# Per-image dynamic 3x3 convolution on eight cores: low-part products in array quarters, statistics summed in fewer products, table constants in the second transfer

## The chip, the cores and the metric

One Trainium2 chip, all 8 cores, each with its own four of the 32 images and no exchange between cores. The metric is device time in microseconds of the slowest core. Three runs of the kernel before took 106.36, 117.74 and 105.46 us. Engines: TensorE (PE in the rows, its weight loads PEld), VectorE (DVE), ScalarE (ACT), GpSimd (POOL) and the SyncE queue (SP), which issues every DMA here.

## The reference

Per image, x has 256 channels of 48x48 float32. What is computed:

```
xn   = groupnorm(x, 32 groups, eps 1e-5)
f    = relu(Wc @ xn + bc)                      # 64 channels
gk   = relu(Wc @ mean(xn) + bc) x Wkk + bkk    # 64 x 3 x 3
sk   = relu(Wc @ blockmax16(xn) + bc)          # 64 x 3 x 3, maxima of 16x16 blocks
dynW = relu(Wck . (gk, sk) + bck)              # 64 x 64 x 3 x 3, one set per image
y    = conv3x3(f, dynW) + b_ad
out  = x + Wf @ y + bf                         # 256 channels
```

## The kernel before, in words

Each of a core's four images n (0 to 3) is held in SBUF as two halves t of 128 lanes. Rows are split by parity: lanes 0 to 63 of `f` hold the even image rows, lanes 64 to 127 the odd ones. The 24 row pairs are cut into three chunks c of 8, so a chunk is 384 columns.

Stages of an image: the group statistics (`group_means`, `group_squares`, each a set of 64x64 float32 products against `gsum`), `normalise` (five VectorE steps, the last writes `wcn_t`, the scaled weights), `project` (one chunk of `f`, float32), `project_shift`, `project_both` or `transpose_features` (block maxima through the same weights), the dynamic weights, the convolution and the output. Images 0 and 1 make the dynamic weights with TensorE from a table `row_table` (`row_tables` on GpSimd, used by `dynamic_weights`); images 2 and 3 make them on VectorE (`gain_part`, `weight_sums`).

The convolution is done in float16 with both factors split into a high and a low part. `conv_tap` and `conv_first` take the taps whose rows are on the lanes already (128x128 products, three per kind: high x high, low weights, low features). `conv_second` takes the remaining taps from `even_stack` and `odd_stack`, copies made by DMA that hold the high features on one half of the lanes and the low features on the other: six pairs of 128x64 products a chunk, three pairs with `dyn_hi`, three with `dyn_lo`; one product of a pair writes the output lanes 0 to 63, the other 64 to 127. `unit(n, c, t)` is one third of one output half: two 64-row float32 products into two banks, which VectorE then adds to X (or ScalarE evacuates to `held` and GpSimd adds, for the three units in `BY_ACT`).

The order on every engine is written out by hand, one call per step, and each engine takes its steps strictly in that order; semaphores do the rest. A bank of PSUM is taken with `take`, which waits for its last reader. Ahead of the first data TensorE runs `keep_warm` products of zeros: 41 before `group_means(0)`, 3 before `group_squares(0)`, 7 before `project(0, 2)`. The constants come in two transfers: `const_in` first, then image 0, then `late_in`. Half 1 of image 0 comes in three pieces, so that VectorE's `strip_stats` can begin early.

Of the kernel before, what the change touches and what calls it, by code (L numbers as in the profile page):

```python
# [36 lines left out]
ACT = mybir.ActivationFunctionType  # L37
# [65 lines left out]
PIECES = 3  # L103

WARM = (41, 3)
# [7 lines left out]
    "row_slots": 2 * TAPSLOTS,  # L113
    "row_weights": CM,
# [4 lines left out]
    "bf": HALVES,  # L119
}  # L120


def build(nc, x, consts, out):
    N = x.shape[0]
    ctx = ExitStack()
    with ctx:
# [9 lines left out]
        def part(name):  # L136
# [6 lines left out]
        row_slots = part("row_slots").rearrange("p (h s) -> p h s", h=PAR)  # L143
# [19 lines left out]
        norm = sb("norm", [P, N, 5])  # L163
# [6 lines left out]
        row_table = sb("row_table", [TABLE_ROWS, PAR, TAPSLOTS, CM])  # L170
# [16 lines left out]
        pieces = [sem(f"piece_{k}") for k in range(PIECES - 1)] + [loaded[0][1]]  # L187
# [18 lines left out]
        neg_ready = sem("neg_ready")  # L206
        spread_ready = sem("spread_ready")
# [44 lines left out]
        UNITS = [(0, 1, 1), (0, 0, 0), (0, 0, 1), (1, 0, 0), (1, 0, 1), (0, 2, 0), (0, 2, 1), (0, 1, 0),  # L252
                 (1, 2, 0), (2, 2, 1), (1, 2, 1), (2, 1, 1), (2, 2, 0), (1, 1, 1), (1, 1, 0), (2, 1, 0),
                 (2, 0, 0), (2, 0, 1), (3, 2, 0), (3, 2, 1), (3, 0, 0), (3, 0, 1), (3, 1, 1), (3, 1, 0)]
        IN_F_PAIR = [(0, 1, 1), (1, 0, 0), (0, 2, 0), (1, 2, 0), (1, 2, 1), (2, 1, 1), (1, 1, 1), (2, 1, 0),
                     (2, 0, 0), (3, 2, 0), (3, 0, 0), (3, 1, 1)]
        BY_ACT = [(0, 1, 1), (1, 0, 0), (2, 1, 1)]
        BY_ROWS = [0, 1]
        DYN_BANK = {(0, 0): 6, (0, 1): 7, (1, 0): 3, (1, 1): 4}
# [6 lines left out]
        def rows_of(n, t, c):  # L266

            rows = X[:, n, t, :].rearrange("p (r s w) -> p s r w", s=PAR, w=SIDE)
            return rows[:, :, CROWS * c:CROWS * (c + 1), :]

# [22 lines left out]
        def half(d, n, b):  # L293

            return d[:, n].rearrange("p k s o -> p (k s o)")[:, HALF_SLOTS * CM * b:HALF_SLOTS * CM * (b + 1)]

# [36 lines left out]
        def _(sp):  # L333
# [30 lines left out]
            for s, sem_in in enumerate(pieces):  # L364
                rows = slice(PIX // PIECES * s, PIX // PIECES * (s + 1))
                sp.dma_start(X[:, 0, 1, rows], xd[0, :, 1, rows]).then_inc(sem_in, 16)  # L366
# [4 lines left out]
            load(2, 1)  # L371
            stack_low(0)
            stack_high(0)
            load(3, 0)
            load(3, 1)
            stack_high(1)
            stack_low(1)
            stack_high(2)
            store(0, 0)
            stack_low(2)  # L380
            store(1, 0)
            store(0, 2)
            store(0, 1)
            stack_high(3)
            stack_low(3)
            store(1, 2)
            store(2, 2)
            store(1, 1)
# [3 lines left out]
            store_unit(3, 2, 1)  # L392
            store_unit(3, 0, 0)
            store_unit(3, 0, 1)
            store_unit(3, 1, 1)
            store_unit(3, 1, 0)
# [3 lines left out]
        def _(pool):  # L400
# [9 lines left out]
            def row_tables():  # L410

                pool.wait_ge(const_in, 16)
# [7 lines left out]
                nc.gpsimd.tensor_tensor(row_table[:],  # L420
                                        row_weights[0:TABLE_ROWS].unsqueeze(1).unsqueeze(1).to_broadcast(shape),
                                        row_slots[0:TABLE_ROWS].unsqueeze(3).to_broadcast(shape), ALU.mult) \
                    .then_inc(row_table_ready, 1)

            def kernel_weights():
# [8 lines left out]
                    .then_inc(gain_tables, 1)  # L434
                shape = [P, TAPSLOTS, CM]
# [13 lines left out]
            def weight_sums(n):  # L449
# [5 lines left out]
                s = pooled[:, n].rearrange("p (s k) -> p k s", k=K).unsqueeze(3).to_broadcast(shape)  # L455
# [3 lines left out]
                nc.gpsimd.tensor_tensor(a, a, b, ALU.add).then_inc(dyn_sum[n], 1)  # L459
# [8 lines left out]
            def weights_low(n):  # L468
# [3 lines left out]
                nc.gpsimd.tensor_tensor(dyn_lo[:, n].rearrange("p k s o -> p (k s) o"), dyn_b[:, gains(n) - 1],  # L472
# [14 lines left out]
            output_weights()  # L487
            f_low(1)
            add_held(1, 0, 0)
            add_held(0, 1, 1)  # L490
            f_low(3)
            add_held(2, 1, 1)

        @block.scalar
        def _(act):
# [28 lines left out]
            def spread_square(n):  # L524
# [3 lines left out]
                                     scale=-1.0).then_inc(neg_ready, 1)  # L528
                act.wait_ge(neg_ready, n + 1)
# [3 lines left out]
            def deviation(n):  # L533

                if n == 0:
                    act.wait_ge(pads_zero, 3)
                act.wait_ge(squares_mm, n + 1)
                nc.scalar.activation(norm[:, n, 4:5], group_variance(n), ACT.Sqrt, bias=eps[:]).then_inc(std_ready, 1)
# [57 lines left out]
            def weights_high(n):  # L596

                act.wait_ge(dyn_sum[n], 1)
                nc.scalar.activation(dyn_hi[:, n].rearrange("p k s o -> p (k s) o"), dyn_a[:, gains(n) - 1], ACT.Relu) \
                    .then_inc(dyn_hi_ready[n], 1)  # L600

            def weights_full(n):

                act.wait_ge(dyn_sum[n], 1)
                nc.scalar.activation(dyn_b[:, gains(n) - 1], dyn_a[:, gains(n) - 1], ACT.Relu).then_inc(dyn_relu, 1)
# [25 lines left out]
            output_bias()  # L631
            own_mean(1, 0)
            own_variance(1, 0)
            bias(0)
            f_high_chunk(2)
            half_high(0, 0)
            f_high_chunk(1)
            f_high_chunk(0)
            f_full(0)
            spread_square(1)  # L640
            own_mean(2, 0)
            deviation(1)
# [683 lines left out]
```

## Time and profile before

| what | us |
|---|---|
| median of three runs | 106.36 |
| lowest run | 105.46 |
| the profiled execution's own time | 104.74 |
| its span on the slowest core (core 2) | 102.2 |
| spans of the other cores | 100.4 to 101.8 |
| TensorE busy on core 2 | 92.3 (91%) |
| VectorE, ScalarE, GpSimd busy | 75.5, 50.9, 22.9 |

The span runs from the first to the last instruction of a core; the execution's own time is 2.5 us longer. Busy shares are averages over the whole span: from 19 us on TensorE hardly ever stands still, before that the kernel waits for data, statistics and constants.

### The profile page before, as it was taken

To read this page: it belongs to the slowest core of one execution; us is meant where nothing else is said; L and a number is where in the kernel's file an instruction comes from. 1 tells how busy PE (TensorE), PEld (TensorE's weight loads), DVE (VectorE), ACT (ScalarE), POOL (GpSimd) and SP (SyncE) were. 2 spreads that over 40 slices of the span, in tenths; PEclk is the share of its full clock that TensorE was granted. 3 is DMA by queue.
4 is the path that set the end of the run, shared out by engine and by line. 5 is a ranking of instruction groups with operands and counts; after the bars stand their busy time and mean duration, and the time that the engine had idled before them with its cause. 6 is when DMAs were issued, how large, how long until landed. Compare 5 with 4: busy or idle time off the path is not lost.

```text
span 101.8 us, 1847 instructions; the slowest of 8 cores (100.4 to 102.2 us)
## 1 busy us (share of the span) xinstructions
PE 92.3 (91%) x667; PEld 46.8 (46%) x667; DVE 75.5 (74%) x141; ACT 50.9 (50%) x79; POOL 22.9 (23%) x29
## 2 busy tenths in 40 slices
PE   0499989999999999999999999999999999999830
PEld 0434547353565466545435466345463445544210
DVE  0487986999869998884999988993098824738780
ACT  5003954987999999576999904208314001000100
POOL 7404999500000004400000093000803300000000
PEclk9999999999999999859999999999999999999997
DMA  2999999999139997240003958880558675474765
GB/s 57 242 250 298 328 373 304 351 321 355 76 72 254 358 380 240 62 114 6 0 0 67 357 157 308 308 315 2 136 134 311 267 284 218 165 306 157 304 267 202
DMA packets 6327, 22.16 MB, mean 218 GB/s; under 512 B 688, under 2 KB 944, under 8 KB 5424
## 3 DMA queue, kind: packets, MB, share of 16 engines
q1 hardware_dynamic: 6320, 22.07, 64.8%
q8 instruction: 5, 0.08, 0.3%
q14 instruction: 2, 0.02, 0.0%
HBM read 9.86 MB, written 9.44 MB: 189 GB/s over the span
## 4 chain that ended last, share of the span: by engine, by line
PE 76%; DMA 11%; DVE 6%; issue 2%; SPq 2%; DVEq 1%; ACT 0%; ACTq 0%
PE ps L1146 18%; PE ps L1103 17%; PE ps L1068 15%; PE ps L1130 12%; DMA X<-x 11%; PE ps L1116 3%; PE ps L1058 3%; DVE X L859 2%; DVE feats L751 2%; PE ps L1001 2%; PE ps L1004 2%; PE ps L989 1%; PE ps L1016 1%; DVE strips L734 1%; SPq L366 1%
## 5 line engine op out<-in xcount | busy, mean ns | idle before, releaser
L859 DVE SCALAR_TENSOR_TENSOR X<-ps,out_bias,X 128x384 f32<-128x384 f32 x42 | 23.3, 612 | 13.9 <-PE ps L1146 13.7
L1146 PE MATMUL ps<-Y,const 64*128 64x384 f32 x96 | 20.1, 525 | 1.0 <-DVE X L859 0.7
L1068 PE MATMUL ps<-X,wcn_t 128*64 128x384 f32 x96 | 17.0, 491 | 0.2
L507 ACT ACTIVATE unused<-X 128x2304 bf16<-128x2304 f32 x6 | 12.7, 2119 | 7.3 <-DMA X<-x 7.2
L610 ACT ACTIVATE Y<-ps 128x384 f32<-128x384 f32 x7 | 3.4, 487 | 22.6 <-PE ps L1130 22.6
L751 DVE TENSOR_REDUCE feats<-X 128x6 f32<-128x1536 f32 x8 | 13.8, 1746 | 0.5 <-DMA X<-x 0.5
L516 ACT ACTIVATE unused<-X,shift 128x2304 bf16<-128x2304 f32 x6 | 13.3, 2210 | 0.1
L1146 PEld LDWEIGHTS ps<-Y,const 64*128 64x128 f32 x96 | 8.4, 190 | 9.7 <-issue 8.4
L954 PE MATMUL ps<-f_hi 128*32 128x448 f16 x51 | 11.9, 395 | 0.0
L465 POOL TENSOR_TENSOR f_lo<-f,f_hi 128x1152 f16<-128x1152 f32 x2 | 4.5, 2226 | 30.1 <-ACT f L593 30.1
L1068 PEld LDWEIGHTS ps<-X,wcn_t 128*64 128x64 f32 x96 | 6.7, 137 | 7.8 <-issue 6.2
L481 POOL TENSOR_TENSOR X<-X,held 128x768 f32<-128x768 f32 x3 | 5.4, 1811 | 20.6 <-ACT held L623 20.6
L1103 PE MATMUL ps<-f_lo,dyn_hi 128*128 128x384 f16 x36 | 8.2, 344 | 0.0
L1130 PE MATMUL ps<-even_stack,dyn_hi 128*64 128x384 f16 x36 | 8.0, 332 | 0.0
L1130 PE MATMUL ps<-odd_stack,dyn_hi 128*64 128x384 f16 x36 | 8.0, 332 | 0.0
L1130 PE MATMUL ps<-odd_stack,dyn_lo 128*64 128x384 f16 x36 | 7.9, 328 | 0.0
L1130 PE MATMUL ps<-even_stack,dyn_lo 128*64 128x384 f16 x36 | 7.9, 328 | 0.0
L954 PEld LDWEIGHTS ps<-f_hi 128*32 128x32 f16 x51 | 5.2, 107 | 5.5 <-issue 2.2
L757 DVE TENSOR_REDUCE feats<-X 128x3 f32<-128x768 f32 x8 | 7.2, 937 | 0.0
L1103 PE MATMUL ps<-f_hi,dyn_lo 128*128 128x384 f16 x27 | 6.3, 349 | 0.0
L734 DVE BATCH_NORM_STATS2 strips<-X 128x6 f32<-128x384 f32 x12 | 5.8, 541 | 0.4 <-DMA X<-x 0.4
L1103 PE MATMUL ps<-f_hi,dyn_hi 128*128 128x384 f16 x27 | 5.9, 343 | 0.0
(109 smaller groups left out, 123.7 us busy)
## 6 DMA issues: line engine op xcount, KB each, us to landing
X<-x SPq DMA_DIRECT2D x7, 1152.0 KB, 12.7
out<-X SPq DMA_DIRECT2D x9, 768.0 KB, 4.2
out<-X SPq DMA_DIRECT2D x6, 384.0 KB, 2.4
X<-x SPq DMA_DIRECT2D x3, 384.0 KB, 9.9
even_stack<-f_lo SPq DMA_DIRECT2D x4, 169.0 KB, 2.7
odd_stack<-f_lo SPq DMA_DIRECT2D x4, 169.0 KB, 3.0
even_stack<-f_hi SPq DMA_DIRECT2D x4, 169.0 KB, 2.9
odd_stack<-f_hi SPq DMA_DIRECT2D x4, 169.0 KB, 3.0
```

What stands on the lines that cost most here:

```text
L481: nc.gpsimd.tensor_tensor(X[:, n, t, at], X[:, n, t, at], held[:, k % 2], ALU.add) \
L507: nc.scalar.activation(unused[:], X[:, n, t, :], ACT.Identity, scale=1.0 / PIX, accum_out=feats[:, n, t, MEAN:MEAN + 1]).then_inc(act_mean, 1)
L516: nc.scalar.activation(unused[:], X[:, n, t, :], ACT.Square, scale=1.0 / SIDE, bias=shift[:, n, t:t + 1], accum_out=feats[:, n, t, VAR:VAR ...
L734: nc.vector.bn_stats(strips[:, n, k, :], X[:, n, 1, STRIP * k:STRIP * (k + 1)]) \
L751: nc.vector.tensor_reduce(found[:, 0:K:K - 1], blocks[:, 0:K:K - 1], AX.XY, ALU.max).then_inc(maxima[n], 1)
L757: nc.vector.tensor_reduce(found[:, 1], blocks[:, 1], AX.XY, ALU.max).then_inc(maxima[n], 1)
L859: ins = nc.vector.scalar_tensor_tensor(out=rows, in0=ps[:, bank + q, 0:CPIX].rearrange("p (r w) -> p r w", w=SIDE), scalar=out_bias[:, t:t ...
L954: nc.tensor.matmul(ps[0:CM // 2, bank, 0:BANK - CM], zeros, f_hi[:, LAST, 0:1, 0:CM // 2].to_broadcast([P, (BANK - CM) // (CM // 2), CM // ...
L1068: mm = nc.tensor.matmul(ps[CM * h:CM * (h + 1), F_BANK + c, 0:CPIX], wcn_t[:, n, t, :], rows_of(n, t, c)[:, h], start=(t == 0), stop=(t == ...
L1103: nc.tensor.matmul(ps[:, conv_bank(n, c), 0:CPIX], w[:, n, kx, 0:2, :].rearrange("p s o -> p (s o)"), f[:, n, r:r + CROWS, kx:kx + SIDE], ...
L1130: mm = nc.tensor.matmul(ps[rows, conv_bank(n, c), 0:CPIX], w[:, n, kx, slot, :], f[:, n, r + CROWS * c:r + CROWS * (c + 1), kx:kx + SIDE], ...
L1146: nc.tensor.matmul(ps[:, bank + q, 0:CPIX], wft[lanes, t, :], Y[lanes, n, CPIX * c:CPIX * (c + 1)], start=True, stop=True).then_inc(out_mm, 1)
```

## The change

Six things are changed. (1) The products of `dyn_lo` in `conv_second` are taken out for four pairs of chunks (`PAIRS`) and done by `conv_low`: each product is 64 rows by 64 columns and uses the high features alone, straight from `f_hi`. For the four products of a tap to lie in four different quarters of the array, images 1 and 3 (`EXCHANGED`) have their output lanes swapped; that needs a second `row_table` with its slots in reverse. (2) The inner variance is summed by the same products as the means (two columns in place of one), ScalarE keeps it with eps in `norm[5]`, and `group_squares` holds the spread alone. (3) `row_slots` and `row_weights` move from the first transfer of constants to the second, and `row_tables` waits for `late_in`. (4) Half 1 of image 0 comes in four pieces (2, 2, 1 and 1 strips). (5) On GpSimd the three table operations of `kernel_weights` wait for `wcn_ready`. (6) All five orders are new: `keep_warm` has 37, 4 and 5 products, no unit goes by ScalarE and GpSimd, and GpSimd makes `f_low` of all images (before: of 1 and 3).

```diff
-PIECES = 3
-WARM = (41, 3)
+PIECE_STRIPS = ((0, 2), (2, 4), (4, 5), (5, 6))
+WARM = (37, 4)
 CONST_COLS = {
...
-    "row_slots": 2 * TAPSLOTS,
-    "row_weights": CM,
     "group_sum": CM,
...
+    "row_slots": 4 * TAPSLOTS,
+    "row_weights": CM,
...
-        BY_ACT = [(0, 1, 1), (1, 0, 0), (2, 1, 1)]
+        BY_ACT = []
+        PAIRS = [((0, 0), (1, 0)), ((1, 2), (2, 2)), ((1, 1), (2, 1)), ((2, 0), (3, 2))]
+        EXCHANGED = (1, 3)
...
             def row_tables():
-                pool.wait_ge(const_in, 16)
+                pool.wait_ge(late_in, 16)
...
-                nc.gpsimd.tensor_tensor(row_table[:],
...
+                for exchanged in range(2):
+                    nc.gpsimd.tensor_tensor(row_table[:, exchanged],
...
             def kernel_weights():
...
+                pool.wait_ge(wcn_ready, 1)
...
             def spread_square(n):
...
+                nc.scalar.activation(norm[:, n, 5:6], group_variance(n), ACT.Identity, bias=eps[:]).then_inc(inner_ready, 1)
...
             def group_squares(n):
...
-                        nc.tensor.matmul(group_variance(n)[lanes], gsum[lanes, :], feats[lanes, n, t, VAR:VAR + 1],
-                                         start=(t == 0), stop=False)
-                    for t in range(HALVES):
-                        mm = nc.tensor.matmul(group_variance(n)[lanes], gsum[lanes, :], spread[lanes, n, t:t + 1],
-                                              start=False, stop=(t == HALVES - 1))
+                        mm = nc.tensor.matmul(group_spread(n)[lanes], gsum[lanes, :], spread[lanes, n, t:t + 1],
+                                              start=(t == 0), stop=(t == HALVES - 1))
...
+            def conv_low(pair):
+                for n, _ in pair:
+                    low_weights(n)
+                for kx in range(K):
+                    for n, c in pair:
+                        for part, r, slot in ((0, 2, 3), (1, 0, 2)):
+                            rows = slice(CM * part, CM * (part + 1))
+                            nc.tensor.matmul(ps[out_lanes(n, part), conv_bank(n, c), 0:CPIX],
+                                             dyn_lo[rows, n, kx, place(n, slot), :],
+                                             f_hi[rows, n, r + CROWS * c:r + CROWS * (c + 1), kx:kx + SIDE],
+                                             start=False, stop=False)
```

VectorE's steps around the first `normalise` (the five rows from RECIPROCAL to `wcn_t`), before:

```order
L734 BN_STATS strips<-X 128x6 x6
L738 BN_AGGR feats<-strips 128x2
L757 TENSOR_REDUCE feats<-X 128x3 x2
L778 RECIPROCAL norm<-norm 128x1
L780 TENSOR_SCALAR norm<-ps,norm 128x1
L781 TENSOR_SCALAR norm<-norm 128x1
L783 TENSOR_SCALAR norm<-norm 128x1
L785 TENSOR_SCALAR wcn_t<-const,norm 128x128
L751 TENSOR_REDUCE feats<-X 128x2x3 x2
```

and now:

```order
L769 BN_STATS strips<-X 128x6 x6
L773 BN_AGGR feats<-strips 128x2
L792 TENSOR_REDUCE feats<-X 128x3
L786 TENSOR_REDUCE feats<-X 128x2x3
L813 RECIPROCAL norm<-norm 128x1
L815 TENSOR_SCALAR norm<-ps,norm 128x1
L816 TENSOR_SCALAR norm<-norm 128x1
L818 TENSOR_SCALAR norm<-norm 128x1
L820 TENSOR_SCALAR wcn_t<-const,norm 128x128
L792 TENSOR_REDUCE feats<-X 128x3
```

The large reduction of half 1 (128x2x3) stands ahead of `normalise(0)` now, a small one (128x3) behind it.

GpSimd from its first table on, with what each step waits for, before:

```order
L414 TENSOR_SCALAR const<-const,bnd 10x24 [waits bounds_ready,const_in]
L416 TENSOR_SCALAR const<-const,bnd 12x64
L420 TENSOR_TENSOR row_table<-const 12x1536 [waits row_scale]
L429 TENSOR_SCALAR const<-const,bnd 128x12 [waits bounds_ready,const_in]
L438 TENSOR_TENSOR per_gain<-const 128x768
```

and now:

```order
L450 TENSOR_SCALAR const<-const,bnd 10x48 [waits bounds_ready,late_in]
L452 TENSOR_SCALAR const<-const,bnd 12x64
L457 TENSOR_TENSOR row_table<-const 12x1536 [waits row_scale]
L457 TENSOR_TENSOR row_table<-const 12x1536
L466 TENSOR_SCALAR const<-const,bnd 128x12 [waits bounds_ready,const_in]
L476 TENSOR_TENSOR per_gain<-const 128x768 [waits wcn_ready]
```

The tables of rows begin at the second transfer of constants, there are two of them, and nothing stands between them.

TensorE around the low products of chunk 0 of images 0 and 1, before and now (`spread` is `group_squares`, L1184 is `conv_low`):

```order
L1130 MATMUL ps<-odd_stack,dyn_hi 64x384
L1130 MATMUL ps<-even_stack,dyn_lo 64x384
L1130 MATMUL ps<-odd_stack,dyn_lo 64x384
L1130 MATMUL ps<-even_stack,dyn_lo 64x384
L1130 MATMUL ps<-odd_stack,dyn_lo 64x384
```

```order
L1040 MATMUL ps<-spread,const 64x1 x3
L1184 MATMUL ps<-f_hi,dyn_lo 64x384 [waits half_lo_1_0,half_lo_1_1,half_lo_0_1,half_lo_0_0]
L1184 MATMUL ps<-f_hi,dyn_lo 64x384 x11
L1200 MATMUL ps<-Y,const 128x384 [waits half_lo_1_0,y_ready_0_2,half_lo_1_1,bias_known,out_weights]
```

Six pairs with `dyn_lo` per pair of chunks have become twelve products in three groups of four, in one block ahead of the two `conv_second`, whose pairs with `dyn_lo` are gone.

## Rows read from the trace of the kernel before

**Rows 1.** Span and mean clock of the slowest core.
```profile
core 2: 102.2 us, clock 0.981
```

**Rows 2.** The page, busy time in 40 slices of the slowest core: TensorE.
```profile
PE   0499989999999999999999999999999999999830
```

**Rows 3.** Chain of waits, slowest core: start, duration, what.
```profile
53.72 0.33 PE ps L989 x8
...
60.52 0.32 PE ps L1001 x4
...
60.90 0.03 PE ps L1001
...
61.34 2.10 PE ps L1130 x24
63.43 1.49 PE ps L1146 x8
...
91.06 1.11 PE ps L1130 x12
```

**Rows 4.** Timeline of VectorE, slowest core, first 20 us: start, duration.
```profile
9.05 0.16 DVE L728 RECIPROCAL bnd<-bnd 128x1 f32<-128x1 f32 x1
9.49 1.75 DVE L751 TENSOR_REDUCE feats<-X 128x6 f32<-128x1536 f32 x1 [0.28 <-DMA X<-x]
11.16 3.03 DVE L734 BATCH_NORM_STATS2 strips<-X 128x6 f32<-128x384 f32 x6
...
14.46 1.75 DVE L757 TENSOR_REDUCE feats<-X 128x3 f32<-128x768 f32 x2
17.57 0.16 DVE L778 RECIPROCAL norm<-norm 128x1 f32<-128x1 f32 x1 [1.36 <-ACT norm L538]
...
18.33 0.85 DVE L785 TENSOR_SCALAR wcn_t<-const,norm 128x128 f32<-128x128 f32 x1
```

**Rows 5.** Timeline of GpSimd, slowest core.
```profile
9.41 0.34 POOL L414 TENSOR_SCALAR const<-const,bnd 10x24 f32<-10x24 f32 x1 [5.74 <-DVE bnd L728]
...
10.24 2.78 POOL L420 TENSOR_TENSOR row_table<-const 12x1536 f32<-12x1536 f32 x1
...
17.55 1.54 POOL L441 TENSOR_TENSOR beside<-beside,const 128x768 f32<-128x768 f32 x1
```

**Rows 6.** Timeline of core 7: GpSimd and VectorE at the same moment.
```profile
17.54 1.55 POOL L441 TENSOR_TENSOR beside<-beside,const 128x768 f32<-128x768 f32 x1
17.62 1.54 DVE L785 TENSOR_SCALAR wcn_t<-const,norm 128x128 f32<-128x128 f32 x1
```

**Rows 7.** Second transfer of constants (L367): its issue on core 2, then issue to landing.
```profile
3.44 0.73 SPq L367 DMA_DIRECT2D const<-consts  x1
...
const<-consts SPq DMA_DIRECT2D x1, 161.5 KB, 10.3
```

**Rows 8.** The same for core 4, and its VectorE behind the strips.
```profile
3.56 0.71 SPq L367 DMA_DIRECT2D const<-consts  x1
...
DMA to landing us min/median/max: 9.4/9.4/9.4
...
14.00 1.75 DVE L757 TENSOR_REDUCE feats<-X 128x3 f32<-128x768 f32 x2
```

**Rows 9.** Timeline of TensorE, slowest core: the first chunk of `project`.
```profile
19.23 1.51 PE L1068 MATMUL ps<-X,wcn_t 128*64 128x384 f32 x8
```

**Rows 10.** `wcn_t` (ns min/median/max), then a group by shape: busy us, mean ns.
```profile
L785 DVE TENSOR_SCALAR wcn_t<-const,norm x4: 345/346/850, 18.3 to 63.9; 128x128 f32<-128x128 f32 x4
...
L1146 PE MATMUL ps<-Y,const 64*128 64x384 f32 x96 | 20.6, 537 | 1.0 <-DVE X L859 0.7 <-ACT held L623 0.2
```

**Rows 11.** Weight loads of the first `keep_warm`, slowest core.
```profile
9.10 0.15 PEld L954 LDWEIGHTS ps<-f_hi 128*32 128x32 f16 x1 [0.22 <-issue]
9.47 5.41 PEld L954 LDWEIGHTS ps<-f_hi 128*32 128x32 f16 x29 [0.22 <-issue]
```

**Rows 12.** Core 4 from 45 to 57 us: length, busy time of each engine, granted clock.
```profile
45.00:57.00 12.00, 11.86 (x88) 5.69 (x84) 11.71 (x19) 11.78 (x19) 0.10 (x1) 1.00 0.28 91
```

More of the change, by code:

```diff
@@ L186, in build @@
         loaded = [[sem(f"loaded_{n}_{t}") for t in range(HALVES)] for n in range(N)]
-        pieces = [sem(f"piece_{k}") for k in range(PIECES - 1)] + [loaded[0][1]]
+        pieces = [sem(f"piece_{k}") for k in range(len(PIECE_STRIPS) - 1)] + [loaded[0][1]]
         stacked = [sem(f"stacked_{n}") for n in range(N)]
@@ L295, in half, with exchanged, place, out_lanes @@
             return d[:, n].rearrange("p k s o -> p (k s o)")[:, HALF_SLOTS * CM * b:HALF_SLOTS * CM * (b + 1)]
+        def exchanged(n):
+            return n in EXCHANGED
+        def place(n, slot):
+            return SLOTS - 1 - slot if exchanged(n) else slot
+        def out_lanes(n, part):
+            part ^= exchanged(n)
+            return slice(CM * part, CM * (part + 1))
+        def by_place(n, table):
+            return table[:, :, ::-1] if exchanged(n) else table
+        def summed(n):
+            return (dyn_b if exchanged(n) else dyn_a)[:, gains(n) - 1]
+        def full_weights(n):
+            return (dyn_a if exchanged(n) else dyn_b)[:, gains(n) - 1]
         def gains(n):
@@ L362, in _ @@
             load(0, 0)
-            for s, sem_in in enumerate(pieces):
-                rows = slice(PIX // PIECES * s, PIX // PIECES * (s + 1))
+            for (k0, k1), sem_in in zip(PIECE_STRIPS, pieces):
+                rows = slice(STRIP * k0, STRIP * k1)
                 sp.dma_start(X[:, 0, 1, rows], xd[0, :, 1, rows]).then_inc(sem_in, 16)
@@ L1126, in conv_second @@
                 low_weights(n)
-                for w in (dyn_hi, dyn_lo):
+                paired = [chunk for pair in PAIRS for chunk in pair]
+                weights = (dyn_hi,) if (n, c) in paired else (dyn_hi, dyn_lo)
+                for w in weights:
                     for kx in range(K):
-                        for rows, f, r, slot in ((slice(0, CM), even_stack, 2, 3), (slice(CM, P), odd_stack, 0, 2)):
-                            mm = nc.tensor.matmul(ps[rows, conv_bank(n, c), 0:CPIX], w[:, n, kx, slot, :],
+                        for part, f, r, slot in ((0, even_stack, 2, 3), (1, odd_stack, 0, 2)):
+                            mm = nc.tensor.matmul(ps[out_lanes(n, part), conv_bank(n, c), 0:CPIX],
+                                                  w[:, n, kx, place(n, slot), :],
                                                   f[:, n, r + CROWS * c:r + CROWS * (c + 1), kx:kx + SIDE],
-                                                  start=False, stop=(w is dyn_lo and kx == K - 1))
+                                                  start=False, stop=(w is weights[-1] and kx == K - 1))
                 mm.then_inc(conv_mm[n][c], 1)
+            def conv_low(pair):
[9 more added lines that the diff above has]
+                                             start=False, stop=False)
             def unit(n, c, t):
@@ L1244, in _ @@
             conv_first(2, 0, 0)
+            conv_first(3, 2, 0)
+            conv_first(2, 0, 1)
             conv_first(3, 2, 2)
+            conv_first(2, 0, 2)
             conv_first(3, 2, 1)
-            conv_first(2, 0, 2)
-            conv_first(2, 0, 1)
+            unit(2, 2, 1)
             unit(2, 1, 0)
+            conv_low(PAIRS[3])
+            conv_second(3, 2)
             conv_second(2, 0)
-            conv_second(3, 2)
-            unit(2, 0, 0)
+            unit(2, 1, 1)
             unit(2, 0, 1)
@@ L1297, in on_lanes @@
         return np.concatenate([a, np.zeros((P - len(a), a.shape[1]))], 0).astype(np.float32)
-    slot_taps = [[K * rows[s] + kx for kx in range(K) for s in range(SLOTS)] for rows in (EVEN_ROWS, ODD_ROWS)]
+    slot_taps = [[K * rows[s] + kx for kx in range(K) for s in order] for order in (range(SLOTS), range(SLOTS)[::-1])
+                 for rows in (EVEN_ROWS, ODD_ROWS)]
     groups = np.kron(np.eye(CM * HALVES // GROUP), np.ones((GROUP // HALVES,) * 2))
```

315 lines of the change are left out of this document (161 added, 154 removed).

## The prediction

> **What bounds the kernel now.** I read the spans first: the slowest core takes 102.2 us with a mean clock of 0.981 [rows 1]. Next the slices: from the eighth on TensorE is busy nine tenths or more [rows 2]. So there are two stages. Up to 19.23 us, where the first chunk of `project` starts [rows 9], the kernel waits for data, statistics and the scaled weights; behind that point it is bound by TensorE's own work, and whatever shortens that work shortens the kernel, as long as VectorE and ScalarE keep up. I call the start of that first chunk T0. The chain of waits shows the same behind T0: TensorE's lines one after another [rows 3]. Ahead of T0 the interesting place is 18.33, where VectorE writes `wcn_t` and takes 0.85 us, while the median of the four is 0.346 [rows 4, 10]. GpSimd's `beside` of 17.55 ends at 19.09, and `wcn_t`, begun at 18.33, ends at 19.18 [rows 4, 5]. On core 7 `wcn_t` begins 0.08 us behind the start of the same GpSimd instruction, takes 1.54 us and ends 0.07 behind its end [rows 6]. The reader should see that VectorE stood still until GpSimd was through.
>
> **The change, part by part.** Everything is reckoned on core 2 of the profiled execution (span 102.2, own time 104.74).
>
> *Low products in quarters.* Twelve records of `conv_second` take 1.11 us alone and twenty-four take 2.10, so twelve cost 0.99, a pair 0.165, and a change of product shape about 0.12 [rows 3]. A pair of chunks has six pairs with `dyn_lo`, 0.99 us; now it has three groups of four. If four run side by side at 0.165, that is 0.50, and four pairs of chunks save 1.98. If only two run side by side it is 0.99 and nothing is saved; if none do, 1.98, and 3.96 are lost. For two at a time both directions are shown: the pairs of `conv_second` split the output lanes, and the eight float32 records of two units, which split the rows, take 1.49 us, 0.19 each, although one lasts 0.54 [rows 3, 10]. Could four small products be issued in 0.165? Small products follow each other at 0.03 [rows 3], four in 0.12. I take the full saving, **-1.98**, nearest to the rows of either direction.
>
> *Statistics.* A `group_squares` takes from 60.52 to 61.34, 0.82 us, and a `group_means`, with half as many products, 0.33 [rows 3]. It now has as few as the latter: 0.49 less for images 1 to 3, **-1.47**. The means' second column streams nothing worth naming. ScalarE's added step delays the spread by some 0.2 us, behind which TensorE has convolution products in the new order for three images, and one more warm product for the first.
>
> *Shapes, waits and cover behind T0.* Walking the new orders with the durations of the trace, I count some 4 more changes of shape, at 0.12 is **+0.5**. New short waits: both units of chunk (0,0) wait for ScalarE, which evacuates it behind the variance of image 3 (about 0.4), a unit of chunk (1,2) waits for VectorE behind `weight_sums(3)` (0.2), some tenths elsewhere; waits of nearly the same size that stand in the old order go. I set **+0.2** for the difference. VectorE loses two `f_low` and gets three units, a half of `dyn_hi` and a feature row, nearly 2 us net; GpSimd loses the held additions and gets two `f_low`, of which the products need the result several us later. SyncE's queue puts `load(3, 0)` ahead of the first stacks and three stores ahead of the stacks of image 2; by my walk the stacks still land more than a microsecond before their products. I cost these at nothing; the cover is TensorE's own work, and it is thin: VectorE is busy 11.71 of 12 us there [rows 12]. Sum behind T0: -1.98 - 1.47 + 0.5 + 0.2 = -2.75, rounded to **-2.8**.
>
> *Ahead of T0.* Four warm products less (0.19 each by twenty-nine loads in 5.41 us [rows 11]) let the means start 0.7 earlier, and the shorter squares gain 0.5. Neither shows, because VectorE now does the large reduction before `normalise(0)`: from 14.46, one small (0.87) and one large (1.67, from 9.49 to 11.16) end at 17.00, and `wcn_t` begins 0.76 behind the first step [rows 4], at **17.79**. The smaller first constants (44 KB less ahead of image 0) and the finer pieces may take 0.1 or 0.2 off; on core 2 the strips hardly wait for data now, so the finer pieces are worth nothing there. Were `wcn_t` to run in 0.35, T0 would be 18.2, **-1.0**.
>
> GpSimd decides. The second constants land at 3.44 + 10.3 = 13.74 [rows 7]; 12 KB more in front of their end are 0.04 us at the rate of the slices. GpSimd starts 0.2 behind its release (VectorE's bounds end at 9.21) and the table 0.83 behind that [rows 4, 5], a table takes 2.78: the first runs from 14.81 to **17.59**, the second from there to 20.37. `wcn_t` is ready to start at 17.6 to 17.8, just behind the start of the second table. On core 4 the same sum gives 12.96 + 3.85 = 16.81 for GpSimd and 14.00 + 3.33 = 17.33 for VectorE [rows 8]: inside the second table by half a microsecond. If the table holds VectorE as `beside` did, `wcn_t` ends at 20.45 and T0 is 20.5: **+1.2**. No large VectorE step of this kind coincides with `row_table` in the trace, so that a table on 12 lanes holds it is not shown; ends: -1.0 and +1.2, and I take +1.2, because both are the same operation at the same rate per element (2.78 for 1536, 1.54 for 768 [rows 5]). The Trainium skill (SBUF — State Buffer, Who interferes with whom) says that a GpSimd instruction that starts first keeps the shared port pair for its whole length from a VectorE instruction in a two-port mode. By it the number of lanes is no matter, and `wcn_t` would start at 20.37 whenever it misses the gap.
>
> **Forecast: the second table holds `wcn_t`.** 104.74 + 1.2 - 2.8 = 103.1 on the profile's footing. The two runs of the before that lie together (105.46 and 106.36, mean 105.9) stand 1.2 above the profiled execution, so I forecast a timed median of **104.3 us**. Chance 0.5.
>
> **Rivals.**
> - *The table does not hold it.* The few lanes take no part in the conflict, or `wcn_t` slips in ahead of the second table. 104.74 - 1.0 - 2.8 = 100.9, timed 102.1. For it: the margin on core 2 is 0.2 us, and core 7 may come before the gap. Against it: the slowest core sets the time, and most need not be lucky. Chance 0.3.
> - *The wait cools TensorE.* The place is T0: after its last warm product at about 17.2 TensorE stands for 3.3 us. In its first microseconds after standing until 4.37 its weight loads come every 0.37 us up to 9.47 and every 0.19 from there [rows 11]: the lower clock level, 1.2 GHz, and then 2.4. If the wait brings the lower level back for as long again (5.1 us from 4.37 to 9.47, doing 2.55 us of work), it costs 2.55: 105.7, timed 106.9, against 104.74 and 105.9, slower than before. It decides at a wait somewhere between none, as T0 stands now, and the 4.4 us of the start. Chance 0.09.
> - *Quarters do not run four at once.* 103.1 + 1.98 = 105.1, timed 106.3. Each direction alone is in the trace, four at once is not. The Trainium skill (TensorEngine Tiling (Array Packing), Gotcha 1: PSUM Pressure) says that different row tiles cannot access one PSUM bank at the same time. Here the two parts of a chunk are different row halves and go to one bank, on different lanes; taken to the letter, it would put them one behind the other, and the saving of 1.98 would be none. Chance 0.05.
> - *VectorE becomes the bound.* Its nearly 2 us of added work lie between its `half_low(1, 1)` and the weights of image 3, where by my walk it never stands still and TensorE's waits have 0.1 to 0.9 us to spare. With TensorE 2.8 us faster, it would give back up to three quarters of those 2 us, 1.5: 104.6, timed 105.8. Chance 0.06.
>
> **Numbers.** The median before, 106.36, and its like are compared at 2%, about what a measurement of this kernel can tell from no change, 2.1 us. The forecast case (1.5% below the two runs' mean, 1.9% below the median) is faster by over 2% in nearly 4 of 10 cases, the rival without the hold nearly always, the three others hardly ever: 0.19 + 0.28 = 0.47. Slower by over 2% needs the cooled clock and more: 0.07. The rest is 0.46. The range reaches from the second case with its small gains (102.1 less 0.9) to just past the case of 106.3: 101.2 to 106.4. The forecast case alone spans 103.3 to 105.3.
>
> **What would show it.** The length of the first `wcn_t` (2 to 2.7 us and an end together with GpSimd's second table, or 0.35), T0 at 20.5 or 18.2; four records of `conv_low` per 0.165 us; `group_squares` at 0.33; the weight loads' spacing behind T0; TensorE's idle time by releaser from T0 + 20 to T0 + 54. I am wrong if the constants land at another time, if GpSimd's table leaves VectorE alone, or if ScalarE's and VectorE's steps come late where I gave them nothing.

## The result, and the profile after

The changed kernel takes **108.77 us** in the median of four runs (108.49 to 109.46); the kernel before took 106.13 beside it (105.46 to 117.74). The ratio of the comparable runs is 1.029, 95% interval 1.019 to 1.039: slower by 2 to 4%. The forecast of 104.3 us (101.2 to 106.4) missed it in size and in sign. In some executions one die shows a lower clock and runs longer; every ratio here and below leaves those out, while the medians take all runs. The profiled execution's own time is 108.49, its span 106.7 on core 7, which takes the place of core 2 [rows 1].

The page of the changed kernel: busy us, then busy tenths in 40 slices, then the chain's shares.

```profile
PE 90.5 (85%) x630; PEld 43.4 (41%) x630; DVE 81.3 (76%) x147; ACT 47.6 (45%) x75; POOL 25.1 (24%) x29
...
PE   0199999199999999999999999798299999999710
...
PEclk9999999958999999999999999999759999999995
...
PE 75%; DVE 13%; DMA 3%; issue 3%; DVEq 1%; ACT 0%
```

TensorE has 37 products less (630) and is busy 1.9 us less than on core 2 of the kernel before, which had 92.5 (the 92.3 of the table above, and [rows 2], are of core 1, nearly the same). So the change did its work. But against [rows 2] there are two holes, in the eighth slice and in the twenty-ninth. The granted clock is low in slices 9 and 10, behind the first, and in slices 29 and 30, with and behind the second. The chain was TensorE's alone from 20.9 to 95.8 us on core 2 before; VectorE now has 13% of the span in it, where it had 4%.

**The first hole** was foreseen. Timeline of core 7 of the changed kernel, GpSimd, VectorE and TensorE (L457 is `row_table`, L820 `wcn_t`, L1104 `project`):

```profile
15.50 5.47 POOL L457 TENSOR_TENSOR row_table<-const 12x1536 f32<-12x1536 f32 x2
18.47 2.58 DVE L820 TENSOR_SCALAR wcn_t<-const,norm 128x128 f32<-128x128 f32 x1
21.10 2.33 PE L1104 MATMUL ps<-X,wcn_t 128*64 128x384 f32 x8 [2.23 <-DVE wcn_t L820]
27.29 1.51 PE L1104 MATMUL ps<-X,wcn_t 128*64 128x384 f32 x8
```

`wcn_t` ends at 21.05, the two tables at 20.97: VectorE stood until GpSimd was through, as in [rows 6]. T0 is 21.10 here, forecast 20.5. The chunk that took 1.51 [rows 9] takes 2.33. On core 4 `wcn_t` slips in between the tables:

```profile
17.68 0.36 DVE L820 TENSOR_SCALAR wcn_t<-const,norm 128x128 f32<-128x128 f32 x1
18.09 1.51 PE L1104 MATMUL ps<-X,wcn_t 128*64 128x384 f32 x8 [0.29 <-DVE wcn_t L820]
22.75 1.51 PE L1104 MATMUL ps<-X,wcn_t 128*64 128x384 f32 x8
```

From the first chunk to the third it is 4.66 us here and 6.19 on core 7, and TensorE waits for nothing in between on either: 1.5 us of the first hole is slow clock, not waiting. Yet core 4, with an early T0 and a full clock there, still spans 102.5.

**The second hole** was not foreseen, and all cores have it. Core 7 again (L503 is `f_low(3)`, L848 and L851 the two steps of `weight_sums(3)`, L894 and L1200 VectorE's and TensorE's parts of `unit`, L1052 `project_both(3)`):

```profile
68.69 0.41 PE L1052 MATMUL ps<-feats,wcn_t 128*64 128x12 f32 x8 [0.75 <-DVE feats L792]
...
71.40 0.95 DVE L848 TENSOR_TENSOR dyn_b<-const,pooled 128x768 f32<-128x768 f32 x1
72.02 2.42 POOL L503 TENSOR_TENSOR f_lo<-f,f_hi 128x1152 f16<-128x1152 f32 x1 [10.60 <-ACT f L632]
...
72.38 2.87 DVE L851 TENSOR_TENSOR dyn_b<-dyn_a,dyn_b 128x768 f32<-128x768 f32 x1
75.28 2.19 DVE L894 SCALAR_TENSOR_TENSOR X<-ps,out_bias,X 128x384 f32<-128x384 f32 x4
...
76.68 1.65 PE L1200 MATMUL ps<-Y,const 64*128 64x384 f32 x4 [2.31 <-DVE X L894]
```

The step L851 takes 2.87 us; the same step for image 2 took 0.96. GpSimd's `f_low(3)` began 0.36 us ahead of it and ends at 74.44; VectorE's step ends 0.81 later, less than the 0.96 that it takes alone. So it did next to nothing before GpSimd was through. The unit behind it in VectorE's order is late, TensorE waits 2.31 us for it, and then runs its four products in 1.65 instead of 0.92. The granted clock by stretches, core 7 (length, TensorE's busy time, clock, then DMA):

```profile
20.00:25.00 5.00, 3.90 (x20) 0.67 0.99 334
25.00:30.00 5.00, 5.00 (x42) 0.99 1.03 320
70.00:75.00 5.00, 4.36 (x34) 1.00 0.32 73
75.00:80.00 5.00, 3.32 (x16) 0.66 0.28 69
80.00:85.00 5.00, 4.94 (x30) 1.00 0.40 158
```

On this core both holes are followed by some 3 us at the lower level (1.2 GHz) in a stretch of five, a mean of two thirds. The first hole was followed by it on all five cores that had it; the second on cores 2, 3, 4, 5 and 7, while cores 0, 1 and 6 waited the same 2.31 us, kept a granted clock of 1.00 and ran the four products in 0.92.

In the kernel before, `f_low(3)` was on GpSimd too, but it began 2.0 us behind the end of the sums (L816 is their second step, L465 `f_low(3)`), core 7:

```profile
67.55 0.96 DVE L816 TENSOR_TENSOR dyn_a<-dyn_a,dyn_b 128x768 f32<-128x768 f32 x1
70.53 2.23 POOL L465 TENSOR_TENSOR f_lo<-f,f_hi 128x1152 f16<-128x1152 f32 x1 [9.66 <-ACT f L593]
```

**A third hold**, a small one, is on every core as well. `f_low(2)`, one of the two that GpSimd gained, runs when VectorE writes `wcn_t` of image 3. Core 7 of the changed kernel:

```profile
59.05 2.36 POOL L503 TENSOR_TENSOR f_lo<-f,f_hi 128x1152 f16<-128x1152 f32 x1 [17.46 <-ACT f L632]
60.40 1.09 DVE L820 TENSOR_SCALAR wcn_t<-const,norm 128x128 f32<-128x128 f32 x1
```

GpSimd ends at 61.41 and `wcn_t` at 61.49. That `wcn_t` took 0.35 on all cores before, 0.74 less. VectorE then works without a pause up to the last maximum of image 3, and the chain runs over it; there TensorE waits 0.75, the row of 68.69 above.

The chain of core 7 shows both the slow clock and the price of the quarters (start, duration, what; L1169 is `conv_second`, L1184 `conv_low`):

```profile
76.68 1.65 PE ps L1200 x4
78.33 1.78 PE ps L1169 x12
...
86.30 0.62 PE ps L1184 x12
86.92 1.11 PE ps L1169 x12
```

Twelve records of `conv_second` take 1.78 in the cold and 1.11 as before [rows 3] when warm. The twelve quarters take 0.62: three times 0.165 and one change of shape of 0.12, as forecast. `group_squares` takes 0.33 of the chain where it took 0.82 [rows 3]:

```profile
58.90 0.33 PE ps L1040 x8
```

### The profile page after: what moved, and what is told of

Read it like the earlier page. It is cut to its first block, busy times and chain, and to the rows that moved or that the text cites. A ratio compares the mean times of both kernels' runs of the same rounds, so it can differ in the third digit from the quotient of the medians.

```text
span 106.7 us, 1787 instructions; the slowest of 8 cores (102.5 to 106.7 us)
## 1 busy us (share of the span) xinstructions
PE 90.5 (85%) x630; PEld 43.4 (41%) x630; DVE 81.3 (76%) x147; ACT 47.6 (45%) x75; POOL 25.1 (24%) x29
## 4 chain that ended last, share of the span: by engine, by line
PE 75%; DVE 13%; DMA 3%; issue 3%; DVEq 1%; ACT 0%
PE ps L1200 18%; PE ps L1140 13%; PE ps L1104 13%; PE ps L992 10%; PE ps L1169 8%; DVE X L894 5%; DMA const<-consts 3%; PE ps L1153 3%; DVE feats L786 3%; PE ps L1094 3%; DVE wcn_t L820 2%; DVE feats L792 2%; PE ps L1028 1%; PE ps L1040 1%; PE ps L1052 1%
## 5 line engine op out<-in xcount | busy, mean ns | idle before, releaser
L894 DVE SCALAR_TENSOR_TENSOR X<-ps,out_bias,X 128x384 f32<-128x384 f32 x48 | 26.4, 609 | 7.6 <-PE ps L1200 7.6
L1200 PE MATMUL ps<-Y,const 64*128 64x384 f32 x96 | 20.6, 535 | 3.2 <-DVE X L894 3.0
L1104 PE MATMUL ps<-X,wcn_t 128*64 128x384 f32 x96 | 17.8, 515 | 2.2 <-DVE wcn_t L820 2.2
L503 POOL TENSOR_TENSOR f_lo<-f,f_hi 128x1152 f16<-128x1152 f32 x4 | 9.2, 2309 | 37.6 <-ACT f L632 37.6
L1200 PEld LDWEIGHTS ps<-Y,const 64*128 64x128 f32 x96 | 8.4, 190 | 11.1 <-issue 10.1
L1104 PEld LDWEIGHTS ps<-X,wcn_t 128*64 128x64 f32 x96 | 6.6, 141 | 10.9 <-issue 8.2
L1169 PE MATMUL ps<-even_stack,dyn_hi 128*64 128x384 f16 x36 | 8.2, 356 | 0.0
L1169 PE MATMUL ps<-odd_stack,dyn_hi 128*64 128x384 f16 x36 | 8.1, 356 | 0.0
L1140 PE MATMUL ps<-f_lo,dyn_hi 128*128 128x384 f16 x36 | 7.6, 328 | 0.0
L1140 PE MATMUL ps<-f_hi,dyn_lo 128*128 128x384 f16 x27 | 5.8, 327 | 0.0
L1169 PEld LDWEIGHTS ps<-even_stack,dyn_hi 128*64 128x64 f16 x36 | 3.7, 118 | 4.7 <-issue 3.8
L457 POOL TENSOR_TENSOR row_table<-const 12x1536 f32<-12x1536 f32 x2 | 5.5, 2748 | 0.1
L1140 PE MATMUL ps<-f_hi,dyn_hi 128*128 128x384 f16 x27 | 5.3, 329 | 0.1
L981 PE MATMUL ps<-wc_abs,ones 128*128 128x64 f32 x4 | 1.1, 428 | 4.9 <-DVE wc_abs L729 4.9
```

The lines of the kernel that those rows point to most:

```text
L503: nc.gpsimd.tensor_tensor(f_lo[inner], f32[:, n % 2], f_hi[inner], ALU.subtract) \
L894: ins = nc.vector.scalar_tensor_tensor(out=rows, in0=ps[:, bank + q, 0:CPIX].rearrange("p (r w) -> p r w", w=SIDE), scalar=out_bias[:, t:t ...
L1104: mm = nc.tensor.matmul(ps[CM * h:CM * (h + 1), F_BANK + c, 0:CPIX], wcn_t[:, n, t, :], rows_of(n, t, c)[:, h], start=(t == 0), stop=(t == ...
L1140: nc.tensor.matmul(ps[:, conv_bank(n, c), 0:CPIX], w[:, n, kx, first:first + 2, :].rearrange("p s o -> p (s o)"), f[:, n, r:r + CROWS, kx: ...
L1169: mm = nc.tensor.matmul(ps[out_lanes(n, part), conv_bank(n, c), 0:CPIX], w[:, n, kx, place(n, slot), :], f[:, n, r + CROWS * c:r + CROWS * ...
L1200: nc.tensor.matmul(ps[:, bank + q, 0:CPIX], wft[lanes, t, :], Y[lanes, n, CPIX * c:CPIX * (c + 1)], start=True, stop=True).then_inc(out_mm, 1)
```

## The experiments

My theory, **P**: two GpSimd instructions that start just ahead of a VectorE step hold it for their whole length; each hold makes TensorE stand for over 2 us, and the clock that falls behind it can add to the price. The rival, **V**: VectorE has become the bound by its added busy time (81.3 us against the 75.6 of core 2 of the kernel before, 5.7 more), and the holds only stand where it would be late anyway. Each of the three parts below tells of the kernels that ran on one chip, beside the kernel before.

**On the first chip** (before: 106.34 us). The changed kernel again:

> The changed kernel itself, as the base of the three runs beside it. Both theories expect about 108.8 us, on most cores a first wcn_t of 2.6 us, and on every core a second VectorE step of weight_sums(3) of 2.9 us in place of 0.96 with a TensorE wait of 2.3 us behind it.

109.33 us (108.42 to 110.08), ratio 1.027 (1.016 to 1.038): the loss is there again.

The second table waits until `wcn_t` is written:

```diff
                 for exchanged in range(2):
+                    if exchanged:
+                        pool.wait_ge(wcn_ready, 1)
```

> The second row table waits for wcn_ready of image 0, so that nothing of GpSimd runs while VectorE writes the first wcn_t, unless the first table does. Theory P (two GpSimd instructions hold VectorE, and the waits they make let TensorE's clock fall): the first wcn_t falls from 2.6 to under 1 us, T0 on the late cores from 21.1 to about 18.9, the first chunk of project from 2.3 back to 1.4 us, the total from 108.8 to about 106 (then the cores decide that had no hold before, at spans near 104). Rival V (VectorE simply has too much work behind T0 and the head is absorbed by it): T0 falls as well, but VectorE's chain behind 59 us ends no earlier and the total moves by less than 1 us.

106.65 us (105.56 to 107.65), ratio 1.011 (1.004 to 1.018). Its core 0 shows the first hole gone and the second as it was (L459, L822 and L1106 are the table, `wcn_t` and `project`; L853 and L1202 the sums and the unit):

```profile
18.32 0.35 DVE L822 TENSOR_SCALAR wcn_t<-const,norm 128x128 f32<-128x128 f32 x1
18.72 1.51 PE L1106 MATMUL ps<-X,wcn_t 128*64 128x384 f32 x8 [0.27 <-DVE wcn_t L822]
18.74 2.75 POOL L459 TENSOR_TENSOR row_table<-const 12x1536 f32<-12x1536 f32 x1 [0.62 <-DVE wcn_t L822]
...
68.57 2.86 DVE L853 TENSOR_TENSOR dyn_b<-dyn_a,dyn_b 128x768 f32<-128x768 f32 x1
72.87 0.92 PE L1202 MATMUL ps<-Y,const 64*128 64x384 f32 x4 [2.31 <-DVE X L896]
```

`f_low(3)` waits until the sums of image 3 are made:

```diff
             def f_low(n):
                 pool.wait_ge(f32_ready, n + 1)
+                if n == 3:
+                    pool.wait_ge(dyn_sum[3], 1)
```

> GpSimd's f_low of image 3 waits for the end of weight_sums(3) on VectorE. Theory P: the second step of weight_sums(3) takes 0.96 us again, TensorE's wait of 2.3 us ahead of unit(1, 2, 1) falls to under 0.5, the clock stays at its upper level there (granted clock 1.0 where it was 0.66), and the total falls by 2.5 to 3.7 us, to about 105.5. Rival V: TensorE then waits at the next VectorE step instead, and the total falls by less than 1 us.

106.12 us (104.98 to 107.55), ratio 1.003 (0.996 to 1.011). Now the first hole stands and the second is gone, core 0:

```profile
18.02 2.67 DVE L822 TENSOR_SCALAR wcn_t<-const,norm 128x128 f32<-128x128 f32 x1
20.75 2.60 PE L1106 MATMUL ps<-X,wcn_t 128*64 128x384 f32 x8 [2.44 <-DVE wcn_t L822]
...
71.97 0.96 DVE L853 TENSOR_TENSOR dyn_b<-dyn_a,dyn_b 128x768 f32<-128x768 f32 x1
73.07 2.23 POOL L505 TENSOR_TENSOR f_lo<-f,f_hi 128x1152 f16<-128x1152 f32 x1 [12.07 <-DVE dyn_b L853]
74.36 0.92 PE L1202 MATMUL ps<-Y,const 64*128 64x384 f32 x4 [0.41 <-DVE X L896]
```

Both waits:

> Both waits of the two kernels before it. Theory P: both gains add up, 108.8 - 3.8 - 3.3 = about 102 us, 4% faster than the kernel before, near what the prediction gave without any hold. Rival V: about 107 us, slower than or like the kernel before.

**103.45 us** (103.02 to 103.56), ratio 0.973 (0.966 to 0.979): faster than the kernel before, though P had expected about 102. By the medians the first wait is worth 2.7 us, the second 3.2, both 5.9; by the ratios 1.7, 2.5 and 5.8. So the worth of both together is firm, and the split between the two is rough. Two waits that leave every instruction in its place on its engine take away the whole loss and more: V falls. VectorE is busy 77.0 us on this kernel's page, 1.4 more than before; the other 4.3 of the 5.7 were time spent held. (Of the 1.4 some 0.6 is still the third hold, which neither wait removes: `wcn_t` of image 3 takes 0.98 there.) What `f_low(3)` runs beside now doesn't mind it, core 0:

```profile
67.88 0.96 DVE L855 TENSOR_TENSOR dyn_b<-dyn_a,dyn_b 128x768 f32<-128x768 f32 x1
68.87 2.19 DVE L898 SCALAR_TENSOR_TENSOR X<-ps,out_bias,X 128x384 f32<-128x384 f32 x4
68.98 2.23 POOL L507 TENSOR_TENSOR f_lo<-f,f_hi 128x1152 f16<-128x1152 f32 x1 [12.07 <-DVE dyn_b L855]
```

The four steps of two units (X and a PSUM bank in) take 2.19 beside GpSimd, as they do elsewhere. The Trainium skill (SBUF — State Buffer, Who interferes with whom) says that a VectorE instruction with two inputs from SBUF contends with a GpSimd instruction that reads SBUF, and one with at most one such input, outside the two-port modes, does not. By that rule, the trace agrees on both sides: 2.87 against 0.96 for the sums, no change for the units.

**On the second chip** (before: 105.07 us). The first question was how much of a hole is the clock. The kernel in which only `f_low(3)` waits, with 22 warm products in place of 5 ahead of `project(0, 2)`, so that TensorE works through the wait:

```diff
-            keep_warm(5, 1)
+            keep_warm(22, 1)
```

> The kernel in which only f_low(3) waits (106.12 us, first wcn_t still held on most cores), with 22 in place of 5 warm products ahead of project(0, 2), some 3.2 us more, which fill TensorE's wait for wcn_t. The hold stays, T0 stays near 21 on the held cores. Theory C (the wait lets the clock fall, and that costs up to 1.6 us on its own): granted clock 1.0 behind T0, the first chunk of project 1.44 us in place of 2.3, and the total falls by about 1 to 1.6, to 104.8. Rival: the slower first products are hidden behind VectorE and ScalarE anyway, and the total stays within 0.5 us of 106.1.

104.54 us (104.07 to 106.84), ratio 0.995 (0.990 to 1.000), against 1.003 with 5: 0.8%, about 0.85 us. The two stood on different chips and their intervals overlap, so by the times alone the gain isn't shown. The trace shows what was removed. Core 0 has the hold as before and no cold chunk behind it (L994 is `keep_warm`):

```profile
16.46 4.33 PE L994 MATMUL ps<-f_hi 128*32 128x448 f16 x22
17.45 2.90 DVE L822 TENSOR_SCALAR wcn_t<-const,norm 128x128 f32<-128x128 f32 x1
20.73 1.51 PE L1106 MATMUL ps<-X,wcn_t 128*64 128x384 f32 x8
```

1.51 for the chunk in place of 2.60, and the granted clock is 1.00 from 18 to 50 us on all eight cores, of which seven were held. So the slow clock is a term of its own beside the wait, and products that nobody needs took it away.

Then whether the kernel before had the same fault in small. It got the wait of part (5) of the change, its three table operations behind `wcn_ready`:

```diff
             def kernel_weights():
...
+                pool.wait_ge(wcn_ready, 1)
```

> The kernel before (106.34 us on this footing) with one wait added: GpSimd's three table operations wait for the first wcn_ready, as in the change. The first wcn_t takes 0.35 in place of 0.5 to 1.6 us. Expected: T0 falls by 0.5 to 1.2 us on the cores that were held, but transpose_features(0) behind the first chunk still waits for the large reduction of half 1, so of it some 0.2 to 0.9 reaches the end: 0 to 0.9% faster. If the hold in the kernel before was hidden altogether: no change.

104.96 us (103.45 to 105.46), ratio 0.987 (0.977 to 0.997). On its core 0 `wcn_t` takes 0.35, where [rows 4, 6] had 0.85 and 1.54, and it takes 0.34 or 0.35 on the others too:

```profile
17.82 0.35 DVE L786 TENSOR_SCALAR wcn_t<-const,norm 128x128 f32<-128x128 f32 x1
18.25 1.49 POOL L439 TENSOR_TENSOR per_gain<-const 128x768 f32<-128x768 f32 x1 [3.88 <-DVE wcn_t L786]
```

So one part of the change removes a hold that the kernel before had on most cores, and another part, the second table, put a longer GpSimd instruction in the place that it had cleared. What the wait is worth by itself is less sure: 1.3% by a ratio that rests on two runs, while the medians are 0.1 us apart.

The quarters taken back out, with both waits in place:

```diff
-        PAIRS = [((0, 0), (1, 0)), ((1, 2), (2, 2)), ((1, 1), (2, 1)), ((2, 0), (3, 2))]
+        PAIRS = []
...
-            conv_low(PAIRS[0])
...
-            conv_low(PAIRS[1])
...
-            conv_low(PAIRS[2])
...
-            conv_low(PAIRS[3])
```

> The kernel with both waits, but without conv_low: the four pairs of chunks do their low products in conv_second again, as pairs of 128x64. Against 103.45 us with the quarters. If four quarter products run side by side: 12 records of conv_low take 0.62 us and 12 of conv_second 1.11 in the trace of the changed kernel, against 2.10 for 24, so it gets slower by 4 x 0.37 = 1.5 to 2.0 us, to about 105.2. If they only ran two at a time or TensorE's time is hidden behind VectorE (rival V): within 0.5 us of 103.45.

104.77 us (104.28 to 105.6), ratio 0.996 (0.992 to 1.000). The kernel with the quarters had 0.973 on the other chip: 2.4 us, to be measured again below.

Two maxima of image 3 moved to a stretch in which VectorE stands still, against the wait of 0.6 to 0.8 us ahead of `project_both(3)`:

```diff
+            middle_maxima(3, 0)
             half_high(1, 0)
+            outer_maxima(3, 0)
             y_out(0, 2)
...
-            outer_maxima(3, 0)
             outer_maxima(3, 1)
             middle_maxima(3, 1)
-            middle_maxima(3, 0)
```

> The kernel with both waits (103.45 us), with two of the four reductions of image 3 on VectorE (half 0) moved from behind unit(1, 0, 1) into its idle times of 1.1 and 1.2 us ahead of y_out(0, 2). If VectorE is the bound between 59 and 76 us: TensorE's waits for the maxima (0.6) and ahead of unit(1, 2, 1) (0.7 and 0.4) go, and the total falls by 1 to 1.7, to about 102.2. If those waits are not what sets the end, or the large reduction delays conv_first(1, 0, 0) by as much: no change within 0.5.

102.79 us (102.12 to 104.49), ratio 0.975 (0.967 to 0.982): the wait is gone, and the ratio is within the interval of the kernel with both waits (0.973).

**On the third chip** (before: 105.19 us, 17 runs) I set the close ones side by side. Both waits again, and without the quarters again:

> The changed kernel with both waits on GpSimd once more, beside three others on one chip: ratio to the kernel before 0.970 to 0.978 expected (0.9725 at first). It is the measure of the three others.

102.85 us (102.19 to 105.35), ratio 0.979 (0.973 to 0.985).

> Both waits, and the quarter products taken out: second steps of 24 half products again for the eight chunks. On one chip with its measure, the forecast of the quarters (1.98 us for four pairs) makes it 1.6 to 2.4 us longer than the kernel with both waits, the ratio near 0.993. If the quarters' gain was waits elsewhere all along, the difference is under 1 us.

104.82 us (103.43 to 106.48), ratio 0.994 (0.989 to 0.999). The quarters are worth 1.6 us by the ratios, 1.97 by the medians. The trace gives 1.48: four times 0.37, which is 2.10 for 24 records of `conv_second` less the 0.62 and 1.11 that stand in their place. The forecast had -1.98 for them and +0.5 for the changes of shape, which is the same 1.48.

> Both waits, and two maxima of image 3 earlier in VectorE's order. If the removed wait for the maxima (0.6 to 0.8 us ahead of the 1x1 products of image 3) lies on the path, 0.5 to 0.8 us under the kernel with both waits on this chip; if the time only moves to the waits for units behind it (0.24 and 0.4 us in the first trace), 0 to 0.3 us under it.

102.70 us (102.22 to 103.18), ratio 0.979 (0.974 to 0.984): no measurable difference. On cores that keep the full clock a gain is there: from `project`'s first chunk to the last unit it is 74.98 us on core 3 of the kernel with both waits (17.61 to 92.59) and 74.73 on core 5 of this one (17.69 to 92.42), and the spans of its five quickest cores are 98.3 to 99.5, those of the other kernel 98.4 to 100.6. Of the 0.63 us of the wait only 0.25 comes through within a core; a wait of 0.24 for VectorE has appeared ahead of an earlier unit. But the slowest core sets the time, and it is 101.4 in both. Its trace, core 3 of the kernel with the moved maxima (L1157 is `conv_tap`), and its clock:

```profile
24.98 0.50 PE L1157 MATMUL ps<-f_hi,dyn_hi 128*128 128x384 f16 x2 [1.12 <-ACT f_hi L618]
```

```profile
26.00:28.00 2.00, 2.00 (x18) 0.99 1.03 327
28.00:30.00 2.00, 2.00 (x16) 0.50 0.75 257
30.00:32.00 2.00, 2.00 (x12) 0.66 0.10 33
```

TensorE waits 1.1 us for ScalarE's first high features, and from 28 us works at half the clock. Cores 2, 3 and 4 have waits of 0.9 to 1.1 and the low clock, and spans of 100.7 to 101.4; the five others wait 0 to 0.6, keep the clock and span 98.3 to 99.5. So what now makes these cores the slowest is a stretch of low clock near 28 us, in which the maxima have no part. That the wait lowers the clock isn't shown: in the kernel with both waits cores 0 and 1 waited 1.2 and 1.1 us and kept it, and cores 5 and 7 waited 0.8 and 0.7 and lost it.

The wait of 0.63 for the maxima is as long as the third hold, core by core. In the kernel with both waits `wcn_t` of image 3 takes 0.96, 1.21 and 0.97 on cores 0, 1 and 3, that is 0.61, 0.86 and 0.62 more than alone, and TensorE waits 0.62, 0.86 and 0.63 for the maxima. No run holds `f_low(2)` back: that the hold makes the wait is read from the trace, and what its absence would give at the end isn't measured.

Last, the unit (1,2,0) ahead of `weight_sums(3)` on VectorE, against the wait of 0.4:

```diff
+            unit(1, 2, 0)
             weight_sums(3)
-            unit(1, 2, 0)
```

> As the one before, and the unit of image 1, lower chunk, first half, ahead of the weight sums of image 3 on VectorE. If VectorE's order alone makes TensorE wait 0.4 us ahead of the second half of that chunk, that wait goes and the time falls by 0.2 to 0.4 us more; if the sums are as urgent as the unit, TensorE waits the same time later for the weights of image 3, and the time is the same or up to 0.5 us longer.

103.68 us (103.31 to 105.94), ratio 0.986 (0.981 to 0.992): 0.8 to 1.0 us longer than the one before, past either expectation. VectorE of core 1 (cores 5 and 6, of the other die, show the same):

```profile
67.72 1.02 DVE L842 SCALAR_TENSOR_TENSOR dyn_a<-per_gain,gain,beside 128x768 f32<-128x768 f32 x1
70.48 1.14 DVE L898 SCALAR_TENSOR_TENSOR X<-ps,out_bias,X 128x384 f32<-128x384 f32 x2 [1.74 <-PE ps L1204]
71.54 0.95 DVE L852 TENSOR_TENSOR dyn_b<-const,pooled 128x768 f32<-128x768 f32 x1
72.52 0.96 DVE L855 TENSOR_TENSOR dyn_b<-dyn_a,dyn_b 128x768 f32<-128x768 f32 x1
```

It stands 1.74 us for a unit whose products TensorE hasn't reached, and the sums, which could have filled that time, come behind it; TensorE then waits 0.88 us for the units behind the sums. What I overlooked is that the unit wasn't there to be done.

## Why the prediction was wrong

**The step that failed** stands under "Shapes, waits and cover behind T0": GpSimd "gets two `f_low`, of which the products need the result several us later", costed at nothing, with the cover given as TensorE's own work. That asks who needs the result of an `f_low`, and not which VectorE step runs beside it. I had written two paragraphs later that such a GpSimd instruction holds VectorE, and applied it to the tables alone.

The larger price is that of `f_low(3)`, which isn't one of the two that GpSimd gets; it was there before, clear of VectorE's sums by 2.0 us, and the sum gave its new place nothing. It runs when ScalarE is done with the features of image 3, and in the new order that is the moment of `weight_sums(3)`. It costs 2.5 us by the ratios and 3.2 by the medians (the kernel in which `f_low(3)` waits against the changed one). TensorE's wait grows from 0.41 to 2.31, which is 1.9 us on every core, and where the clock falls, as on core 7, the cold products behind it take 0.7 (1.65 for 0.92) and 0.7 (1.78 for 1.11) longer. The smaller price is that of `f_low(2)`, one of the two: about 0.6 us of TensorE's waiting by the third hold.

**The clock was given 0.09** as a rival for a wait at T0. It fell there on all five held cores, and on five of eight at the second hole. Its price at T0 is 1.5 us by core 7 against core 4, where I had 2.55 from the start of the kernel. TensorE stood 2.2 us and not 3.3, because its last warm product ended at 18.9 and not at 17.2. A forecast that expects TensorE to wait over 2 us should have had the cooling in the sum, at least by half: 104.3 would have been 105 to 106, still short by the second hole.

**The first hold was right** in mechanism, place and nearly in size: T0 21.10 against 20.5, `wcn_t` 2.58 where 2 to 2.7 was named. It fell on cores 0, 1, 5, 6 and 7; 2, 3 and 4 slipped through, core 3 with 0.81 for `wcn_t`. The constants landed later than I reckoned: GpSimd's tables started at 15.50 on core 7, not at 14.81.

**Quarters and squares were right**: 0.62 for twelve quarters, 1.6 us for the four pairs by the ratios against 1.98 less 0.5 for the changes of shape, and 0.33 for `group_squares`. The rival in which quarters don't run four at once fell with it: twelve in pairs would have taken about 1.1 (0.99 and a change of shape), and they took 0.62, with the two parts of a chunk on different lanes of one bank. The Trainium skill (TensorEngine Tiling (Array Packing), Gotcha 1: PSUM Pressure) has it that different row tiles can't access one PSUM bank at the same time. Here the trace differs from that, and the measured 0.62 decides.

**The small waits were set too low**: +0.2 for the difference. Behind T0 the kernel before waited 0.6 us on core 7, the kernel with both waits 1.5 on its core 3, which keeps the full clock: 0.63 for the maxima, which goes with the third hold, then 0.41 and twice about 0.2 at units (0.69 at the last unit stand in both). That is +0.9. From T0 to the last unit core 7 of before took 76.59 (19.22 to 95.81), core 3 of the kernel with both waits 74.98: 1.6 less where I had 2.8. The waits explain 0.7 of the gap; the rest, 0.5, lies in pieces that I haven't told apart. VectorE as a bound was a rival at 0.06. The waits for it are there, but they are small, and the largest of them is a hold and not its own work.

With the two large holds gone the kernel takes 2.3 to 2.9 us less than the one before; my rival "the table does not hold it" had forecast 3.8 less. The changes themselves were worth 60 to 75% of what the sum said, and two unguarded starts on GpSimd cost 5.8 by the ratios.

## What to carry to other kernels

When a change moves work onto GpSimd, ask of every one of its long instructions which VectorE step runs at that moment, and not only who needs its result: here a step with two operands in SBUF (the sums) and a short one (`wcn_t`) stood until GpSimd was through. Ask it again of instructions that the change leaves where they are, when the order around them moves. A wait on a semaphore that lets the urgent step go first costs little where GpSimd has slack, and two of them were worth a little over 5% here. Price a wait of TensorE with the clock that may fall behind it, and measure an order change on the slowest core: a wait removed elsewhere shows in the other cores' spans alone.

## What the hardware showed

- A GpSimd instruction on 12 lanes (`row_table`, 2.75 us) holds a VectorE instruction on 128 lanes as fully as one on 128 lanes does: `wcn_t` took up to 2.90 us (2.58 on core 7 of the changed kernel), alone 0.35, and ended 0.08 behind the table there; beside `beside` on 128 lanes it took 1.54 and ended 0.07 behind it [rows 6].
- The clock can fall after stands of TensorE of 2.2 to 2.8 us, and the next products then run wholly or in part at 1.2 GHz (2.33 and 2.60 for 1.51). It isn't sure to fall: on cores 0, 1 and 6 of the changed kernel a stand of 2.31 us was followed by four products in 0.92, the warm time, and on core 2 of the kernel in which `f_low(3)` waits one of 2.59 us by a chunk in 1.51.
- It can also fall with no stand at all: on core 2 of the kernel before TensorE is busy without a pause from 36 to 49 us, and the granted clock is 0.50 from 44 to 47 (length, TensorE's busy time, clock, then DMA):

```profile
36.00:43.00 7.00, 7.00 (x83) 1.00 0.92 272
44.00:47.00 3.00, 3.00 (x10) 0.50 0.36 95
```

- Holding goes both ways a little: `f_low(3)`, begun while VectorE's L848 ran, took 2.42 us in place of 2.23.
